# The last group of rows of a filtered graph layer in two halves, and a branch moved ahead of a wait

### What is the reference?

```python
def layer(h, adj, W_proj, b_proj, W_gcn, b_gcn):      # h: 8192 x 128, adj: 8192 x 8192
    filt = tanh(adj * adj) * (adj > 0)
    # keep the 350 largest of each row (rows with fewer nonzeros keep all)
    new_adj = top_k_kept(filt, 350)
    h2 = tanh(h @ W_proj + b_proj)
    return relu(new_adj @ (h2 @ W_gcn) + b_gcn)

out = layernorm(x + layer(x, adj, ...))               # over the 128 columns
```

### What does the change do?

The last group of rows is accumulated in two banks, 256 rows in each, and each half is finished by itself: all products of the last chunk for half 0, then half of those for half 1, then the transposes of half 0 and the small products of the bound, then the rest of half 1. The store is in two parts. One chunk of the last group (k % 4 == 3) is squared on ScalarE; the last group is counted in two pieces a chunk, not four. The two small 0/1 matrices of the bound are loaded late, into a buffer that is free by then, and some buffers share memory. Engines wait for the stores behind the branch, or inside of the general path.

```diff
-        on_vector = [k % ON_VECTOR == 0 or k < HEAD or LAST <= k < ALL - 1 for k in range(ALL)]
+        on_vector = [k % ON_VECTOR == 0 or k < HEAD or LAST <= k < ALL - 1 and k % 4 != 3 for k in range(ALL)]
...
+        last_acc = (acc[:, (GROUPS - 1) % 2, 0:HALF], work[:, 5, 0:HALF])
...
-            sp.wait_ge(o_ready, GROUPS)
-            sp.dma_start(out_rows[0], o_sb[:, :].rearrange("p (t d) -> p t d", t=TILES)).then_inc(o_stored, 16)
+            for half in range(2):
+                sp.wait_ge(o_ready, GROUPS + half)
+                tiles = slice(2 * half, 2 * half + 2)
+                sp.dma_start(out_rows[0, :, tiles, :], o_sb[:, half * HALF:(half + 1) * HALF]
+                             .rearrange("p (t d) -> p t d", t=2)).then_inc(o_stored, 16)
...
+            def add_half(half):
+                dve.wait_ge(feat_turned, GROUPS + 1 + half)
+                cols = slice(half * HALF, (half + 1) * HALF)
+                V.tensor_tensor(y_sb[:, cols], work[:, 2 + half, cols], x_sb[:, cols], ALU.add).then_inc(y_ready, 1)
+                dve.wait_ge(y_ready, GROUPS + 2 + half)
+                for t in range(2 * half, 2 * half + 2):
+                    V.bn_stats(stats[:, t, :], y_sb[:, t * D:(t + 1) * D]).then_inc(stats_ready, 1)
+                moments(stats_ready, STEPS + 6 * half + 2, slice(2 * half, 2 * half + 2), mv_ready)
+
+            def scale_half(half):
+                dve.wait_ge(norm_step, 2 * GROUPS - 1 + half)
+                for t in range(2 * half, 2 * half + 2):
+                    ins = V.tensor_scalar(o_sb[:, t * D:(t + 1) * D], y_sb[:, t * D:(t + 1) * D], mean[:, t:t + 1],
+                                          rstd[:, t:t + 1], ALU.subtract, ALU.mult)
+                ins.then_inc(o_ready, 1)
...
+            add_half(0)
             dve.wait_ge(bound_mm, 2)
...
-            finish(GROUPS - 1)
-            dve.wait_ge(norm_step, 2 * GROUPS - 1)
             dve.wait_ge(o_stored, 16 * (GROUPS - 1))
...
+            scale_half(0)
             dve.wait_ge(bound_turned, 1)
             V.tensor_reduce(bound_all[:, :], work[0:1, 0, 0:D], AX.X, ALU.max).then_inc(bound_step, 1)
             dve.wait_ge(bound_step, 4)
             V.tensor_scalar(over_i[:, :], bound_all[:, :], TOP + 0.5, None, ALU.is_gt).then_inc(flag_ready, 1)
+            add_half(1)
+            scale_half(1)
...
             over = dve.value_load(over_i[0:1, 0:1])
-            dve.wait_ge(o_ready, GROUPS)
             with dve.If(over > 0):
+                dve.wait_ge(o_ready, GROUPS + 1)
                 exact_rows(dve, V, moments)
...
-                many = STRIPS // TILES
-                for t in range(TILES):
-                    if c * TILES + t >= 2:
-                        act.wait_ge(a_counted, c * TILES + t - 1)
-                    S.activation(junk[:, t % 2], a_chunk(k)[:, t * many:(t + 1) * many, :], ACT.Sign,
-                                 accum_out=a_count[:, c, t:t + 1]).then_inc(a_counted, 1)
+                for part, strips in enumerate((slice(0, FEW), slice(FEW, STRIPS))):
+                    if c + part >= 1:
+                        act.wait_ge(a_counted, 2 * c + part)
+                    S.activation(junk[:, 0:strips.stop - strips.start, :], a_chunk(k)[:, strips, :], ACT.Sign,
+                                 accum_out=a_count[:, c, part:part + 1]).then_inc(a_counted, 1)
...
             over = act.value_load(over_i[0:1, 0:1])
-            act.wait_ge(o_stored, 16 * GROUPS)
             with act.If(over > 0):
+                act.wait_ge(o_stored, 16 * (GROUPS + 1))
...
+            act.wait_ge(o_stored, 16 * (GROUPS + 1))
...
+            def multiply_last_group(k):
...
+                for b in range(BLOCKS):
+                    for half in range(2):
+                        at = b * GROUP + half * HALF
+                        ins = T.matmul(last_acc[half], g_sb[:, c, b, :], t_tiles[:, k % T_RING, at:at + HALF],
+                                       start=(c == 0 and b == 0), stop=False)
+                ins.then_inc(used, 1)
...
-            for k in range(ALL - LEAD, ALL):
-                multiply(k)
+            for k in range(ALL - LEAD, ALL - 1):
+                multiply_last_group(k)
+            multiply_half(ALL - 1, 0, 0, BLOCKS)
+            multiply_half(ALL - 1, 1, 0, BLOCKS // 2)
             pe.wait_ge(f_counted, 4 + COUNTS)
-            pe.wait_ge(a_counted, TILES * CHUNKS)
...
+            pe.wait_ge(a_counted, 2 * CHUNKS)
+            turn_back_half(0)
+            pe.wait_ge(same_loaded, 32)
...
-            turn_back(GROUPS - 1)
+            multiply_half(ALL - 1, 1, BLOCKS // 2, BLOCKS)
             pe.wait_ge(bound_step, 3)
             T.transpose(work[0:1, 0, 0:D], bound_max[:, :], eye_sb[:, :]).then_inc(bound_turned, 1)
+            turn_back_half(1)
...
-            pool.wait_ge(mv_ready, GROUPS)
-            G.tensor_tensor(rstd[:, :], var_eps[:, :], minus_half[:, :], ALU.pow).then_inc(norm_step, 1)
-            pool.wait_ge(o_stored, 16 * GROUPS)
+            for half in range(2):
+                tiles = slice(2 * half, 2 * half + 2)
+                pool.wait_ge(mv_ready, GROUPS + half)
+                G.tensor_tensor(rstd[:, tiles], var_eps[:, tiles], minus_half[:, tiles], ALU.pow).then_inc(norm_step, 1)
 
             pool.wait_ge(flag_ready, 1)
             over = pool.value_load(over_i[0:1, 0:1])
             with pool.If(over > 0):
+                pool.wait_ge(o_stored, 16 * (GROUPS + 1))
```

More of the change, by code:

```diff
@@ L23 @@
 STRIPS = GROUP // 32
+FEW = STRIPS // TILES
+HALF = GROUP // 2
 A_RING = 3
@@ L63, in build @@
         g_sb = sb("g_sb", [D, CHUNKS, BLOCKS, D])
-        junk = sb("junk", [D, 2, STRIPS // TILES, QUARTER], BF16)
+        junk_sb = sb("junk", [D, (STRIPS - FEW) * QUARTER // 2])
+        junk = junk_sb[:, :].bitcast(BF16).rearrange("p (i n) -> p i n", n=QUARTER)
         x_sb = sb("x_sb", [D, GROUP])
@@ L69, in build @@
         eye_sb = sb("eye_sb", [D, D])
-        same_row_sb = sb("same_row_sb", [D, D])
-        same_fold_sb = sb("same_fold_sb", [D, D])
         fold_sb = sb("fold_sb", [D, FOLDS])
         fold_bf = sb("fold_bf", [D, FOLDS], BF16)
-        wp_sb = sb("wp_sb", [D, D])
-        wg_sb = sb("wg_sb", [D, D])
         bp_sb = sb("bp_sb", [D, 1])
@@ L84, in build @@
         minus_half = sb("minus_half", [D, TILES])
-        a_count = sb("a_count", [D, CHUNKS, TILES])
+        a_count = sb("a_count", [D, CHUNKS, 2])
         f_count = sb("f_count", [D, COUNTS])
-        bound = sb("bound", [D, TILES + GROUPS - 1])
+        bound = sb("bound", [D, 2 + GROUPS - 1])
         bound_max = sb("bound_max", [D, 1])
@@ L93, in build @@
         x_all = g_sb[:, :, :, :].rearrange("p (w u) b d -> p w (u b) d", u=2)
+        wp_sb = junk_sb[:, 0:D]
+        wg_sb = junk_sb[:, D:2 * D]
         x_t = (feat, y_sb, o_sb, x_sb)
+        same_row_sb, same_fold_sb = t_tiles[:, 0, 0:D], t_tiles[:, 0, D:2 * D]
         h2_t = t_tiles[:, T_RING - 1, :].rearrange("p (s m q r) -> p s m q r", s=2, q=4, r=32)
@@ L105, in build @@
         consts_loaded = sem("consts_loaded")
+        same_loaded = sem("same_loaded")
         x_first_loaded = [sem(f"x_first_loaded{q}") for q in range(4)]
@@ L243, in exact_rows @@
                 V.bn_stats(stats[:, 0, :], y_sb[:, 0:D]).then_inc(e_step, 1)
-                moments(e_step, at + 7, 1, e_mv)
+                moments(e_step, at + 7, slice(0, 1), e_mv)
         @block.sync
@@ L256, in _ @@
                     .then_inc(x_wide_loaded[w - 1], 16)
-            for dst, src in ((bg_sb[:, :], b_gcn.rearrange("(d a) -> d a", a=1)), (fold_sb[:, :], fold),
-                             (same_row_sb[:, :], same_row), (same_fold_sb[:, :], same_fold)):
+            for dst, src in ((bg_sb[:, :], b_gcn.rearrange("(d a) -> d a", a=1)), (fold_sb[:, :], fold)):
                 sp.dma_start(dst, src).then_inc(consts_loaded, 16)
@@ L262, in _ @@
             for g in range(GROUPS):
+                if g == GROUPS - 1:
+                    sp.wait_ge(used, T_RING + ALL - 3)
+                    for dst, src in ((same_row_sb, same_row), (same_fold_sb, same_fold)):
+                        sp.dma_start(dst, src).then_inc(same_loaded, 16)
                 if g >= 1:
@@ L302, in finish @@
                     V.bn_stats(stats[:, t, :], y_sb[:, t * D:(t + 1) * D]).then_inc(stats_ready, 1)
-                moments(stats_ready, (TILES + 4) * g + TILES, TILES, mv_ready)
+                moments(stats_ready, (TILES + 4) * g + TILES, slice(0, TILES), mv_ready)
             def moments(step, at, tiles, done):
-                half = stats[:, 0:tiles, :]
+                half = stats[:, tiles, :]
                 dve.wait_ge(step, at)
-                V.tensor_tensor(mean[:, 0:tiles], half[:, :, 1], half[:, :, 4], ALU.add).then_inc(step, 1)
-                V.tensor_tensor(diff[:, 0:tiles], half[:, :, 1], half[:, :, 4], ALU.subtract).then_inc(step, 1)
```

(96 more changed lines are left out.)

### What did one profiled run look like?

How to read it: one execution, slowest core, us unless ns; L and a number is a source line. 1 busy time by engine, 2 the same in 40 slices (tenths; PEclk the granted TensorE clock), 3 DMA queues, 4 the chain that set the end, 5 groups by cost and what they waited for, 6 DMA issues and landing times.

```text
span 1027.8 us, 9124 instructions
## 1 busy us (share of the span) xinstructions
PE 1005.0 (98%) x3311; PEld 444.0 (43%) x3311; DVE 931.2 (91%) x459; ACT 931.6 (91%) x484; POOL 803.5 (78%) x1075
## 2 busy tenths in 40 slices
PE   8899899999999999999999999999999999999995
PEld 5644344444444444444444444444444444444432
DVE  0879999999999989999998999999899999989992
ACT  7797998989899998989989898998989899899993
POOL 6477988889888878878887897888798788878301
PEclk9899999999999999999999999999999999999998
DMA  9968998989798888979888897988889798888601
GB/s 317 347 217 295 319 312 273 302 270 329 249 312 293 284 283 283 320 246 313 292 285 285 273 322 248 317 291 282 290 271 319 250 321 281 282 296 288 208 1 32
DMA packets 167711, 282.57 MB, mean 275 GB/s; under 512 B 83056, under 2 KB 100080, under 8 KB 167664
## 3 DMA queue, kind: packets, MB, share of 16 engines
q0 software_dynamic: 147456, 269.03, 78.5%
q1 hardware_dynamic: 19632, 12.73, 4.1%
q10 hardware_dynamic: 576, 0.20, 0.1%
HBM read 277.17 MB, written 4.19 MB: 274 GB/s over the span
## 4 chain that ended last, share of the span: by engine, by line
PE 90%; DVE 5%; issue 2%; DMA 1%; ACT 1%; SPq 0%; POOL 0%; POOLq 0%; ACTq 0%
PE acc L546 80%; PE work L535 6%; DVE t_tiles L332 2%; DVE a_tiles L323 2%; PE acc L523 2%; PE work L513 1%; DMA g_sb<-in_x 1%; PE acc L554 1%; PE work L504 1%; ACT t_tiles L414 0%; DVE a_tiles L325 0%; DVE stats L302 0%; SPq L251 0%; ACT g_sb L443 0%; DVE y_sb L297 0%
## 5 line engine op out<-in xcount | busy, mean ns | idle before, releaser
L546 PE MATMUL acc<-t_tiles,g_sb 128*128 128x512 f32 x2048 | 897.1, 596 | 2.3 <-ACT t_tiles L414 1.5
L638 POOL DMA_DIRECT2D a_tiles<-in_adj x1024 | 745.1, 736 | 164.9 <-PE work L535 105.0
L546 PEld LDWEIGHTS acc<-t_tiles,g_sb 128*128 128x128 f32 x2048 | 384.2, 190 | 491.4 <-issue 485.0
L332 DVE STREAM_TRANSPOSE t_tiles<-a_tiles 128x4096 f32<-128x4096 f32 x128 | 568.1, 4438 | 29.2 <-ACT a_tiles L392 28.1
L414 ACT ACTIVATE t_tiles<-t_tiles 128x4096 f32<-128x4096 f32 x127 | 458.6, 3611 | 61.4 <-DVE t_tiles L332 60.9
L392 ACT ACTIVATE a_tiles<-a_tiles 128x4096 f32<-128x4096 f32 x104 | 375.4, 3610 | 2.9 <-DVE a_tiles L325 2.9
L325 DVE TENSOR_SCALAR a_tiles<-a_tiles 128x4096 f32<-128x4096 f32 x104 | 234.8, 2258 | 6.4 <-DMA a_tiles<-in_adj 6.4
L323 DVE SCALAR_TENSOR_TENSOR a_tiles<-a_tiles 128x4096 f32<-128x4096 f32 x24 | 105.3, 4386 | 28.0 <-DMA a_tiles<-in_adj 28.0
L535 PE MATMUL work<-a_tiles,fold_bf 128*32 128x512 bf16 x960 | 65.9, 393 | 3.1 <-issue 3.1
L616 POOL TENSOR_TENSOR o_sb<-y_sb,mean 128x512 f32<-128x512 f32 x15 | 26.5, 1765 | 39.1 <-DVE var_eps L317 38.8
L535 PEld LDWEIGHTS work<-a_tiles,fold_bf 128*32 128x32 bf16 x960 | 19.9, 94 | 54.9 <-issue 40.6
(11 more groups left out here) (49 smaller groups left out, 125.4 us busy)
## 6 DMA issues: line engine op xcount, KB each, us to landing
a_tiles<-in_adj POOLq DMA_DIRECT2D x1024, 256.0 KB, 4.8
x_sb<-in_x SPq DMA_DIRECT2D x16, 256.0 KB, 2.7
out_dram<-o_sb SPq DMA_DIRECT2D x16, 256.0 KB, 3.3
g_sb<-in_x SPq DMA_DIRECT2D x3, 1024.0 KB, 10.5
g_sb<-in_x SPq DMA_DIRECT2D x4, 256.0 KB, 3.9
eye_sb<-in_eye ACTq DMA_DIRECT2D x1, 64.0 KB, 3.3
wp_sb<-in_L_gnn_W_proj ACTq DMA_DIRECT2D x1, 64.0 KB, 3.7
wg_sb<-in_L_gnn_W_gcn ACTq DMA_DIRECT2D x1, 64.0 KB, 6.2
```

The costliest lines, as they stand in the source:

```text
L332: V.transpose(t_tiles[:, k % T_RING, :].rearrange("p (b i r) -> p i b r", i=STRIPS, r=32), a_chunk(k).rearrange("p i (b r) -> p i b r", r= ...
L546: ins = T.matmul(acc[:, g % 2, :], g_sb[:, c, b, :], t_tiles[:, k % T_RING, b * GROUP:(b + 1) * GROUP], start=(c == 0 and b == 0), stop=(c ...
L638: pool.dma_start(a_tiles[32 * q + j:32 * q + 32:4, n % A_RING, :, :], strips[j::4, :, at:at + RUN]).then_inc(a_loaded[n % A_RING], 16)
```

### What were the times without the change?

| what | value |
|---|---|
| time, median of 3 runs (lowest, highest) | 1029.28 us (1027.27, 1030.33) |
| the profiled execution's own time | 1029.57 us |
| its span in the profile | 1027.8 us |
| granted TensorE clock, mean | 0.992 |
| PE busy | 1005.0 us (98%) |
| ACT busy | 931.6 us (91%) |
| DVE busy | 931.2 us (91%) |
| POOL busy | 803.5 us (78%) |

### What was predicted before the run?

TensorE was taken to bound the end, with a serial tail behind its last pass. Stall, last chunk, tail, store and branch summed as -1.5 + 0.8 - 0.8 - 0.4 - 2.1 = -4.0 us: 1025.3 us, range 1022.8 to 1028.4.

### Faster or slower?

| | before | after |
|---|---|---|
| time, median of 7 runs (lowest, highest) | 1029.13 us (1027.27, 1030.33) | 1024.3 us (1022.95, 1026.26) |
| the profiled execution's own time | 1029.57 us | 1022.95 us |
| its span | 1027.8 us | 1021.2 us |
| granted TensorE clock, mean | 0.992 | 0.997 |

The account below looks back on a forecast made before the run.

Parts of the forecast that it names:

- The branch: Program end, behind the last store's landing: every branch is taken under the store, 2.1 us off the 2.6 us remaining.
- The store: Last store at the end of the kernel: with half the bytes it lands perhaps 0.4 us sooner.
- the two terms from issue to end: From the last store's issue to the end: store landing 0.4 us sooner and branches under the store 2.1 us off.
- The stall: TensorE's wait of 1.53 us for a tanh before its last three chunks: removed by cheaper chunk 123, 1.5 us off.
- TensorE's last chunks: Inside TensorE's last chunk: two transposes and two small products put between, about 0.8 us more.
- narrow passes: Last group's products: halving them doubles the passes to 256, with no loss expected.
- The rival: Last group's products: if a 256-column pass took 0.24 us, 7 us lost, about 1032 us; chance of slower 0.08.
- The tail: Behind the last pass: width-dependent work loses about 1.5 us, half 1 is delayed about 0.7 us; 0.8 us off.

### Why the prediction came true in its sum and not in its terms

The time fell from 1029.13 to 1024.3 us where 1025.3 was forecast. The main cause is that two things at the end of the program now run under the last half's tail and its store: GpSimd's DRAIN (an instruction that each engine runs at the program's end) of 2.7 us, which stood behind the landing of the last store, and TensorE's branch around the general path, 3.5 to 3.8 us, which stands behind the flag. The end came 3.65 us behind that landing in the trace before and 0.45 us in the one after. That takes two things at once: the branch ahead of the wait, which frees GpSimd, and the flag known early, which frees TensorE. From the last turn back of the full groups to the end the kernel before took 107.27 us. With the branch moved alone it took 106.25, with the branch moved and the flag judged before the last scaling 104.38, and with the whole change 103.32. So 2.9 of 3.95 us came from the branch and the early flag, which need no halves, and 1.1 us from all the rest on top.

- *The branch: "every branch is taken under the store", 2.1 us off behind the landing.* The step held for GpSimd and was mis-sized: the end came 3.65 us behind the landing before and 0.45 us after, 3.2 us off. The prediction took 3.3 us for the landing, the median of 16 stores, and so saw 2.6 us behind it; the last store itself landed in 2.3 us. It also took the order of branch and wait for sufficient, and counted the early flag only as a delay of half 1; TensorE's branch, which waits for the flag and not for the store, is in none of its terms. With the branch moved and the old place of the flag, the stretch from store to end fell from 5.95 to only 4.91 us, because the flag came 0.33 us behind the store's issue and the end 4.58 us behind the flag. With the whole change but the flag judged last it grew from 3.35 to 4.70 us.

 What ends last shows in the rows of the flag's load, of the branch and of the DRAIN (POOLq, PEldq and ACTq stand for instructions of GpSimd, TensorE and ScalarE that leave the engine itself idle; the durations are in ns, the start in us). Before:

```profile
L653 POOLq TENSOR_LOAD <-over_i x1: 487/487/487, 1024.2 to 1024.2; - x1
L654 POOLq COMPARE_BRANCH  x1: 50/50/50, 1024.7 to 1024.7; - x1
L53 POOLq DRAIN  x1: 2677/2677/2677, 1024.9 to 1024.9; - x1
...
L585 PEldq COMPARE_BRANCH  x1: 3758/3758/3758, 1022.8 to 1022.8; - x1
L53 PEldq DRAIN  x1: 73/73/73, 1026.6 to 1026.6; - x1
```

 With the branch moved alone:

```profile
L53 POOLq DRAIN  x1: 2677/2677/2677, 1020.8 to 1020.8; - x1
...
L586 PEldq COMPARE_BRANCH  x1: 3658/3658/3658, 1020.6 to 1020.6; - x1
L53 PEldq DRAIN  x1: 73/73/73, 1024.3 to 1024.3; - x1
```

 After:

```profile
L655 PEldq COMPARE_BRANCH  x1: 3538/3538/3538, 1015.3 to 1015.3; - x1
L55 POOLq DRAIN  x1: 2730/2730/2730, 1017.2 to 1017.2; - x1
...
L55 ACTq DRAIN  x1: 8/8/8, 1020.9 to 1020.9; - x1
```

 Before, GpSimd loaded the flag once the store had landed, branched in 0.05 us and ran its DRAIN until 1027.5; the engines' last exchange of semaphores took the 0.24 us to the end. TensorE was through at 1026.7, only 0.85 us sooner. With the branch moved alone GpSimd was through at 1023.4, but TensorE, whose branch begins with the flag in any order, only at 1024.4, 0.2 us ahead of the end. After, TensorE was through at 1018.9 and GpSimd at 1019.9, and the end came with the landing. The two run side by side and the later one counts, so the halves with the early flag were worth 0.80 us, the branch alone 1.02, and both 3.95.

 Of TensorE's branch the DMA traffic tells more. The kernel before from 1021.8 to 1027.8 us, in 40 slices of 0.15 us:

```profile
DMA  0000002999996020300000000000000000000040
GB/s 0 0 0 0 0 0 82 314 290 283 300 290 178 10 55 0 109 0 0 0 0 0 0 0 0 0 0 0 0 0 0 0 0 0 0 0 0 0 109 0
...
q8 instruction: 2, 0.03, 2.2%
```

 The store's data are through by 1024.1 us, and the burst at 1024.2 (16 KB) is on q8, a DMA queue that carries instructions. The Trainium skill, "Runtime: NRT & Kernel Launch", section "Instruction fetch mechanics", says that a taken branch to a target outside of the loaded pages has to fetch it by DMA before the engine goes on. The trace agrees for TensorE: in all eight traces such a packet was through 1.4 us before that branch ended, whether the branch took 3.38 or 3.88 us. The burst at 1027.5 is not what the end waited for: with the waits put back ahead of the branch 3.6 us passed from landing to end without any DMA traffic. Why GpSimd's DRAIN takes 2.7 us stays open.

- *The store: half the bytes land 0.4 us sooner.* This step failed. The last half landed in 2.9 us in the trace after, and in 1.8 to 2.9 us in five traces with halves, this one among them; a whole store took 2.3 to 2.7 us in three without. The Trainium skill, "DMA: Bandwidth & Descriptors", section "Anatomy of one DMA — SWDGE (gpsimd) path", puts the greater part of a small transfer's time down to a constant part of about 2 us. The landings here, which don't follow the bytes, agree with that, though these stores come from another engine's queue than GpSimd's.

 Together the two terms from issue to end came to -2.60 us where -2.5 was forecast: two misses that cancel.

- *The stall: a square moved from VectorE takes TensorE's wait of 1.5 us off.* This step failed in its size: chunk 125 began 0.66 us earlier, not 1.5. VectorE did get ahead, by 2.1 us at the transpose of chunk 125, but ScalarE took the square and then ran counts and tanhs back to back, 7.4 us a chunk against TensorE's 6.9, so that the tanh of chunk 125 began only 0.65 us sooner and waits of 0.26 and 0.27 us opened ahead of chunks 124 and 125. With the square put back on VectorE, chunk 125 began 0.69 us later again, and the end came 0.3 us later, as that run's last store landed 0.3 us sooner.

- *TensorE's last chunks: 0.8 us more for the transposes and products put between.* Right: 21.76 us against 21.02. Also right was that narrow passes cost nothing worth naming. The chain of the trace after has two passes of 256 columns in 0.43 us, as long as one of 512 columns, each with its own weight load hidden:

```profile
993.22 0.43 PE acc L604 x2
993.65 0.43 PE work L604 x2
```

 The rival, 0.24 us a pass and 1032 us in all, did not come about.

- *The tail: 0.8 us off, as only what depends on width halves, and the early half and the flag delay half 1 by 0.7 us.* The direction was right and the size too small: from the last pass to the last store 6.29 us became 4.86, 1.43 us off. Relu, sum, statistics and scaling lost 1.4 us together, close to the 1.5 forecast. Half of the columns took the power from 1.01 to 0.69 us, which was forecast to lose nothing; the delay of half 1 was about 0.6 us (its transposes end at 13.55 + 0.44 = 1013.99, its sum begins at 1014.62).

- *What the sum left out.* The two traces differ by 2.65 us more at the start, where the constants are loaded later. The granted clock, 0.50 against 0.80 between 44 and 48 us and 0.79 against 1.00 between 104 and 112 us, goes with it, and it isn't tied to the start: with the constants loaded late, too, but the square on VectorE, the clock was 0.50 and 0.79 again and the first turn back came at 137.38 us against 137.44 before; with the old start and the branch moved alone it was 0.73 and 1.00, and 135.26. So the 2.65 us are no part of the change that these runs could show.

### What carries over to other kernels?

A decision that the host program never sees, such as a flag with a branch at the end, has a latency of its own, here 4.4 to 4.6 us from flag to end, 3.4 to 3.7 us of them TensorE's branch. Moving the branch ahead of a wait hides it only if the flag is known that much before the wait ends, so look first where the flag is computed: moving the branch alone gave 1.0 us, and judging the flag in an idle gap of VectorE on top gave another 1.9 us. Read the branch and the DRAIN of every engine by their lines, too, as no busy time shows them. When two traces are compared, find a mark that both share and count from there to the end, or a difference in the clock at the start is booked to the change.

### What did the runs show of the hardware that was not expected?

- A power on GpSimd took 1.01 us for 128x4 elements and 0.69 us for 128x2: even here the width counts.
- The landing of a store of 128 KB took 1.8 to 2.9 us in one and the same place of five traces, a spread of 1.1 us where 0.4 us was hoped for from halving it.
- Of the 3.65 us between the landing of the last store and the end in the kernel before, GpSimd's load of the flag took 0.49 us, its branch 0.05 and its DRAIN at the program's end 2.68. With both done ahead, the end came 0.4 us behind the landing.
- The same branch took 3.4 to 3.9 us on TensorE in eight traces and 0.04 to 0.07 us on the other engines.
